# Where the mean over features is taken off: in the graph layer's input instead of at its output

### What is the reference?

```python
h = jnp.maximum(_layernorm(x, axis=-1), 0.0)          # x is 5120 x 64, adj is 5120 x 5120
u = par_u[0] * par_u[1] * (diag_u[:, None] * ego_u @ W_u) + ego_u     # ego is h: 2048 users
i = par_i[0] * par_i[1] * (diag_i[:, None] * ego_i @ W_i) + ego_i     # and 3072 items
e = jnp.concatenate([u, i], axis=0)
h = adj @ (adj.T @ e)
mu = jnp.mean(h, axis=-1, keepdims=True)
var = jnp.var(h, axis=-1, keepdims=True)
out = (h - mu) * jax.lax.rsqrt(var + LN_EPS) * ln_gamma + ln_beta + res   # res is the first h
return x + out
```

### What was edited?

The feature mean of `e` is subtracted on VectorE, in place, after strips 0 and 1 have been projected from the uncentred `e`. For those two strips TensorE multiplies both halves of `t` with a 128 x 64 matrix that adds the halves and removes the mean, twice side by side into a free bank, in place of the addition on VectorE; ScalarE spreads from that bank. With the result already centred, the squares are taken directly from `acc`, the variances are products of the squares with a two-column matrix of ones (`halves`), gamma (now one value per partition) is applied in the copy to SBUF, and the rows are turned by transposes. The core of the diff:

```diff
-        center = sb("center", [P, P])
-        center_gamma = sb("center_gamma", [P, P])
+        center = sb("center", [P, D])
+        halves = sb("halves", [P, 2])
...
+                def copy_whole(st):
+                    act.wait_ge(projected[st][LAST], TURN)
+                    s.copy(tT_hi[:, :], t_ps[:, st, 0:W]).then_inc(tT_hi_copied, 1)
+
+                def spread_centered(st):
+                    act.wait_ge(tT_centered, 2 * (st + 1))
+                    spread_rows(centered_banks[st])
...
-                copy_hi(0, 0)
+                copy_whole(0)
                 copy_quarter(0)
-                copy_quarter(1)
-                spread(0)
-                copy_quarter(2)
-                copy_quarter(3)
+                spread_centered(0)
+                for q in range(1, 4):
+                    copy_quarter(q)
                 move_last(0, 1, True)
-                copy_hi(0, 1)
-                spread(1)
+                copy_whole(1)
+                spread_centered(1)
...
+                def by_gamma(dst, src):
+                    return s.activation(dst, src, ACT.Copy, scale=gamma_sb)
+
+                def square_bank(a):
+                    if a == 0:
                         act.wait_ge(rows4_final, 2 * QUADRANTS)
+                    if a == 2:
+                        act.wait_ge(yT_copied, 2)
+                    s.activation(of_bank(sq1, a), acc[:, a, :].rearrange("p (r i) -> p r i", i=Q), ACT.Square)\
+                        .then_inc(squared1, 1)
...
+                act.wait_ge(last_final, 2)
+                s.activation(sq1[:, LAST, :], acc[:, LAST, :], ACT.Square).then_inc(last_squared1, 1)
+                by_gamma(yT[:, LAST, :], acc[:, LAST, :]).then_inc(yT_last_copied, 1)
                 root_y(0)
+                for a in range(QUADRANTS):
+                    square_bank(a)
+                for n in range(1, CHUNKS):
+                    root_y(n)
...
+                def center_e(c):
+                    dve.wait_ge(projected[1][c], TURN)
+                    v.reduce_sum(var1[:, c, :], tiles(e_sb, c), AX.X).then_inc(e_mean, 1)
+                    dve.wait_ge(e_mean, c + 1)
+                    v.scalar_tensor_tensor(out=tiles(e_sb, c), in0=var1[:, c, :].unsqueeze(2).to_broadcast([P, CHUNK, D]),
+                                           scalar=-1.0 / D, in1=tiles(e_sb, c), op0=ALU.mult, op1=ALU.add)\
+                        .then_inc(e_centered, 1)
...
-                add_halves(0, 0)
                 turn_chunk(0, 0, 3)
                 turn_t(0, 0)
                 dve.wait_ge(x_plus_h, CHUNKS)
                 for g in range(ROWS4):
                     turn_chunk(0, 1, g)
+                for c in range(CHUNKS):
+                    center_e(c)
                 turn_last(0, 1)
-                add_halves(1, 1)
                 turn_t(1, 1)
...
+                def copy_bank(a):
+                    if a == 2:
+                        dve.wait_ge(rows4_final, 2 * QUADRANTS)
+                    if a < 2:
+                        dve.wait_ge(squared1, a + 1)
+                    v.tensor_scalar(of_bank(yT, a), acc[:, a, :].rearrange("p (r i) -> p r i", i=Q), gamma_sb, None, ALU.mult)\
                         .then_inc(yT_copied, 1)
...
                 scale_y(0)
+                for a in (2, 3, 0, 1):
+                    copy_bank(a)
+                for n in range(1, CHUNKS):
+                    scale_y(n)
...
+                def center_t(st):
+                    pe.wait_ge(tT_hi_copied, st + 1)
+                    for n in range(2):
+                        t.matmul(centered_banks[st][0:D, n * W:(n + 1) * W], center[:, :], tT_hi[:, :], start=True, stop=True)\
+                            .then_inc(tT_centered, 1)
+
                 for q in range(4):
+                    if q == 1:
+                        pe.wait_ge(center_made, 2)
+                        center_t(0)
...
                 for c in range(CHUNKS - 1):
+                    pe.wait_ge(e_centered, c + 1)
                     project_chunk(1, 0, c)
+                    if c == 0:
+                        center_t(1)
                 apply(1, 0, 1)
+                pe.wait_ge(e_centered, CHUNKS)
                 project_chunk(1, 0, LAST)
...
-                def center_y(n):
+                def var_y(n):
                     c = ORDER[n]
                     for r in range(HALF):
-                        ins = t.matmul(y_banks[c][0][:, r * P:(r + 1) * P], yT[:, c, r * P:(r + 1) * P], center[:, :],
+                        ins = t.matmul(y_banks[c][1][:, 2 * r:2 * r + 2], sq1[:, c, r * P:(r + 1) * P], halves[:, :],
                                        start=True, stop=True)
-                    ins.then_inc(y_centered, 1)
+                    ins.then_inc(var1_made, 1)
-                def gamma_y(n):
+                def turn_y(n):
                     c = ORDER[n]
                     for r in range(HALF):
-                        ins = t.matmul(y_banks[c][1][:, r * P:(r + 1) * P], yT[:, c, r * P:(r + 1) * P],
-                                       center_gamma[:, :], start=True, stop=True)
-                    ins.then_inc(y_times_gamma, 1)
+                        ins = t.transpose(y_banks[c][0][:, r * P:(r + 1) * P], yT[:, c, r * P:(r + 1) * P], ident[:, :])
+                    ins.then_inc(y_turned, 1)
...
-                pe.wait_ge(yT_copied, QUADRANTS)
-                for n in range(1, CHUNKS + 1):
-                    if n < CHUNKS:
-                        if n == CHUNKS - 1:
-                            pe.wait_ge(y_scaled, 1)
-                        center_y(n)
-                    if n > 1:
-                        gamma_y(n - 1)
+                pe.wait_ge(squared1, QUADRANTS)
+                pe.wait_ge(y_scaled, 1)
+                for n in range(1, CHUNKS):
+                    var_y(n)
+                    if n == 1:
+                        pe.wait_ge(yT_copied, QUADRANTS)
+                    turn_y(n)
```

More of the change, by code:

```diff
@@ L76, in gnn_kernel @@
         ident = sb("ident", [P, P])
-        center = sb("center", [P, P])
-        center_gamma = sb("center_gamma", [P, P])
-        vectors = sb("vectors", [P, 2 * D + 4])
-        gamma_sb, beta_sb, par_sb = vectors[:, 0:D], vectors[:, D:2 * D], vectors[:, 2 * D:2 * D + 4]
+        center = sb("center", [P, D])
+        halves = sb("halves", [P, 2])
+        vectors = sb("vectors", [P, D + 8])
+        beta_sb, gamma_sb, par_sb = vectors[:, 0:D], vectors[:, D:D + 1], vectors[:, D + 4:D + 8]
         eps_sb = sb("eps_sb", [P, 1])
@@ L125, in gnn_kernel @@
         turn1 = ctx.enter_context(nc.psum_tensor("turn1", [P, 512], FP32))
-        y_banks = {LAST: (t_ps[:, 0, :], t_ps[:, 1, :]), 0: (acc[:, 0, :], acc[:, 1, :]), 1: (acc[:, 2, :], acc[:, 3, :]),
-                   2: (acc[:, LAST, :], turn1[:, :]), 3: (t_ps[:, 0, :], t_ps[:, 1, :])}
+        y_banks = {LAST: (t_ps[:, 0, :], t_ps[:, 1, :]), 0: (turn1[:, :], t_ps[:, 1, :]),
+                   1: (acc[:, LAST, :], acc[:, 1, :]), 2: (t_ps[:, 0, :], acc[:, 2, :]),
+                   3: (acc[:, 0, :], acc[:, 3, :])}
+        centered_banks = [acc[:, 2, :], turn1[:, :]]
         turn = [turn1, t_ps[:, 1, :]]
-        quarters = [acc[:, 0, :], acc[:, 1, :], turn1[:, :], acc[:, LAST, :]]
+        quarters = [acc[:, 0, :], t_ps[:, 0, :], turn1[:, :], acc[:, LAST, :]]
         x_landed = [sem(f"x_landed{c}") for c in range(CHUNKS)]
@@ L148, in gnn_kernel @@
         center_made = sem("center_made")
-        center_gamma_made = sem("center_gamma_made")
+        halves_made = sem("halves_made")
         w2_zeroed = sem("w2_zeroed")
@@ L174, in gnn_kernel @@
         tT_hi_copied = sem("tT_hi_copied")
+        tT_centered = sem("tT_centered")
         tT_made = sem("tT_made")
+        e_mean = sem("e_mean")
+        e_centered = sem("e_centered")
         tT_spread = sem("tT_spread")
@@ L183, in gnn_kernel @@
         yT_last_copied = sem("yT_last_copied")
-        y_centered = sem("y_centered")
         squared1 = sem("squared1")
+        last_squared1 = sem("last_squared1")
         var1_made = sem("var1_made")
         std1_made = sem("std1_made")
-        y_times_gamma = sem("y_times_gamma")
+        y_turned = sem("y_turned")
         y_scaled = sem("y_scaled")
@@ L209, in quadrant_copy, with of_bank @@
             return dst[:, :, :, u, :], src[:, :, :, a, :]
+        def of_bank(t, a):
+            return t[:, 0:ROWS4, :].rearrange("p g (r a i) -> p (g r) a i", a=QUADRANTS, i=Q)[:, :, a, :]
         def wait_move(engine, i, b, peeled):
@@ L259, in _ @@
                 gp.memset(ident[:, :], 0.0).then_inc(pool_order, 1)
-                gp.memset(center[:, :], 0.0).then_inc(pool_order, 1)
+                gp.memset(center[:, :], -1.0 / D).then_inc(pool_order, 1)
                 gp.memset(zero_sb[:, :], 0.0).then_inc(pool_order, 1)
+                gp.memset(halves[:, :], 0.0).then_inc(pool_order, 1)
                 pool.wait_ge(pool_order, 1)
@@ L264, in _ @@
```

(76 more changed lines are left out.)

### Where does the old version spend its time?

How to read it: one execution, slowest core, us unless ns; L and a number is a source line. 1 busy time by engine, 2 the same in 40 slices (tenths; PEclk the granted TensorE clock), 3 DMA queues, 4 the chain that set the end, 5 groups by cost and what they waited for, 6 DMA issues and landing times.

```text
span 387.7 us, 10754 instructions
## 1 busy us (share of the span) xinstructions
PE 376.2 (97%) x4510; PEld 202.1 (52%) x4510; DVE 274.8 (71%) x267; ACT 210.3 (54%) x415; POOL 154.0 (40%) x160
## 2 busy tenths in 40 slices
PE   6899999999999999999999999999999999999984
PEld 5764555554546354554546354555545364545354
DVE  5997664998757676877667687768777576877136
ACT  4833674767654828374563829274563729283032
POOL 3894632623624615516234160606233350615013
PEclk9999999999999999999999999999999999999999
DMA  7999999999999999999899989989898989000002
GB/s 229 352 348 348 350 349 350 350 350 348 349 349 348 348 348 348 348 315 326 282 315 296 314 293 310 299 257 328 277 319 290 313 295 319 20 0 2 2 29 108
DMA packets 106071, 107.78 MB, mean 278 GB/s; under 512 B 2377, under 2 KB 104777, under 8 KB 106057
## 3 DMA queue, kind: packets, MB, share of 16 engines
q1 hardware_dynamic: 105760, 107.55, 87.1%
q10 hardware_dynamic: 296, 0.02, 0.1%
HBM read 106.25 MB, written 1.31 MB: 277 GB/s over the span
## 4 chain that ended last, share of the span: by engine, by line
PE 94%; DVE 2%; ACT 1%; DMA 1%; issue 1%; ACTq 0%; POOL 0%; POOLq 0%
PE t_ps L665 44%; PE acc L683 37%; PE acc L695 9%; DMA at<-in_L_gnn_diag_i_dram 1%; PE acc L655 1%; PE acc L744 1%; ACT tT_q L408 1%; PE t_ps L744 1%; PE acc L751 0%; DVE a_in L584 0%; DVE at L489 0%; DVE a_in L599 0%; DVE a_in L604 0%; ACT at_last L414 0%; PE t_ps L751 0%
## 5 line engine op out<-in xcount | busy, mean ns | idle before, releaser
L531 DVE STREAM_TRANSPOSE at<-a_in 128x1024 f32<-128x1024 f32 x160 | 184.3, 1209 | 44.8 <-issue 23.2
L280 POOL TENSOR_TENSOR moved<-a_in,zero_sb 32x512 f32<-32x512 f32 x114 | 117.5, 1030 | 187.0 <-DMA a_in<-in_adj_dram 179.9
L665 PE MATMUL t_ps<-a_in,e_sb 128*64 128x256 f32 x1600 | 177.0, 380 | 0.0
L665 PEld LDWEIGHTS t_ps<-a_in,e_sb 128*64 128x64 f32 x1600 | 113.2, 137 | 69.5 <-issue 14.5
L683 PE MATMUL acc<-at,t_rep 32*64 32x512 f32 x2560 | 142.7, 590 | 0.3 <-DVE t_rep L551 0.3
L396 ACT COPY moved<-a_in 32x512 f32<-32x512 f32 x190 | 116.9, 615 | 20.9 <-DMA a_in<-in_adj_dram 16.5
L683 PEld LDWEIGHTS acc<-at,t_rep 32*64 32x64 f32 x2560 | 54.6, 132 | 85.9 <-issue 85.0
L408 ACT COPY tT_q<-tT_sb 32x256 f32<-32x256 f32 x160 | 64.5, 403 | 19.6 <-DVE tT_sb L544 16.2
L401 ACT COPY tT_hi<-t_ps 64x256 f32<-64x256 f32 x20 | 7.4, 368 | 105.9 <-PE t_ps L665 105.8
L536 DVE STREAM_TRANSPOSE at_last<-moved 128x2048 f32<-128x2048 f32 x19 | 43.0, 2263 | 3.5 <-POOL moved L280 3.5
L544 DVE TENSOR_TENSOR tT_sb<-t_ps,tT_hi 64x512 f32<-64x512 f32 x20 | 13.6, 679 | 36.5 <-ACT tT_hi L401 36.5
(11 more groups left out here) (71 smaller groups left out, 91.2 us busy)
## 6 DMA issues: line engine op xcount, KB each, us to landing
a_in<-in_adj_dram SPq DMA_DIRECT2D x100, 1024.0 KB, 8.8
resid<-in_x_dram SPq DMA_DIRECT2D x5, 256.0 KB, 4.8
out_dram<-a_in SPq DMA_DIRECT2D x5, 256.0 KB, 2.0
at<-in_L_gnn_W_u_dram SPq DMA_DIRECT2D x2, 16.0 KB, 3.6
at<-in_L_gnn_W_i_dram SPq DMA_DIRECT2D x2, 16.0 KB, 3.6
at<-in_L_gnn_par_u_dram ACTq DMA_DIRECT2D x1, 0.0 KB
at<-in_L_gnn_par_i_dram ACTq DMA_DIRECT2D x1, 0.0 KB
at<-in_L_gnn_diag_u_dram ACTq DMA_DIRECT2D x1, 8.0 KB, 4.1
```

The source lines that it names most:

```text
L280: gp.tensor_tensor(dst, src, zero, ALU.subtract).then_inc(last_moved[b], 1)
L531: v.transpose(dst, src).then_inc(turned[b][g], TURN // 2)
L665: ins = t.matmul(t_ps[o:o + D, b, 0:W], e_sb[:, c * CHUNK + r, :], a_in[:, slot, r, :], start=(c == 0 and r < 2), stop=(c == CHUNKS - 1 an ...
```

### How fast was the old version?

| | before |
|---|---|
| median of three runs | 389.8 us |
| the profiled execution, its own time | 389.55 us |
| its span in the profile | 387.7 us |
| TensorE matmuls busy | 376.2 us (97%) |
| VectorE busy | 274.8 us (71%) |
| ScalarE busy | 210.3 us (54%) |
| GpSimd busy | 154.0 us (40%) |
| HBM read | 106.25 MB |

### What did the forecast say?

TensorE was taken to bound the kernel from first strip to end; 1.4 - 0.6 + 1.2 - 3.2 = -1.2 us gave 388.6 us, 8 in 10 between 387.3 and 390.1.

### Faster or slower?

Slower: a run takes 1.0% more time than it did.

The changed kernel takes 393.81 us (median of four executions, 393.5 to 394.26) against 389.83 us: a ratio of 1.0105, 95% interval 1.0092 to 1.0117. The profiled execution took 394.26 us and its span is 392.1 us, against 387.7 us before. The forecast was 388.6 us, in a range up to 390.1.

What follows compares the result with a forecast made beforehand.

Steps and rivals of the forecast that it cites:

- the tail: Behind the last strip: four chunks at some 1.15 us each instead of 1.8; the stretch falls from 9.7 to 6.5 us, -3.2 us.
- TensorE bounds the kernel from the first strip to the end: Whole kernel: TensorE's work follows without a gap, so time added early or taken off the serial tail counts in full.
- Early matmuls: First two strips: two added matmuls per strip, 0.88 us a strip, partly swallowed by a 0.33 us wait; about +1.4 us.
- Rows of the last chunk inside the last strip: Middle of the last strip: two products of about 1.09 us become a two-column product and four transposes; about -0.6 us.
- The longer wait for squares: Behind the last strip: TensorE waits for four squares and two VectorE copies, about 2.6 us instead of 1.4; +1.2 us.
- The forecast's reason for a worse case: Tail: weight loads make two-column products cost 1.0 us a chunk and the squares' wait grows; 390.8 us, no separate chance given.
- a product with ones at full clock: In each of the tail's four chunks: 0.65 us, an estimate since it is limited by weight loads.
- The last addition: End of the tail: the last chunk's addition stays on the path at 1.02 us.

Runs made afterwards that it cites:

- the early part alone: The kernel before with the mean taken off e on VectorE and off the first two strips' t on TensorE, its end unchanged: 391.02 us, ratio 1.0037.

### Why was the prediction wrong?

The main cause: behind the last strip of the changed kernel TensorE's granted clock falls from 1.00 to 0.50 and stays there to the end, and the tail that was to become 3.2 us shorter became 2.0 us longer. Two things had to be undone to keep the clock, an idle wait of 2.61 us (1.37 before) and variance products (products of the squares with a matrix of ones) of only two columns. With the wait filled by 22 transposes and the products made 128 columns wide, and nothing else altered, the kernel took 389.36 us instead of 393.81 (0.9988 of the kernel before against 1.0105), with the clock at 0.998 to 1.0 in every execution.

The steps, one by one:

- That TensorE bounds the kernel from the first strip to the end, so that early time is paid in full: right. What was added ahead of the second strip's application, 1.66 us, stood at the last strip undiminished.
- Early matmuls, forecast +1.4 us: measured +1.66 us in the trace, and with the early part alone the kernel took 391.02 us, 1.0037 (1.0025 to 1.0048) of the time before. The miss lies in the first strip: its centring product took 1.05 us where 0.88 was assumed, and the four transposes behind it took 0.59 us where four had taken about 0.44, so the first strip cost 0.87 us net of TensorE's old wait and the second 0.79.
- Rows of the last chunk inside the last strip, forecast -0.6 us: measured -0.50 us (1.98 to 1.48). The old stretch was two products of 1.09 and 0.89 us, not of 1.09 us each.
- The longer wait for squares, forecast +1.2 us: measured +1.24 us, with the pattern foreseen (VectorE 1.42 us for two banks, then ScalarE 1.09 us for two squares).
- The tail, forecast 3.2 us shorter because "each of four chunks costs some 1.15 us": this step failed. A chunk took 2.45 us (the first 2.82), because the granted clock was 0.50 from 377.5 us to the end. The wait was priced as 1.2 us of delay and as nothing else, and the two-column products as cheap work; what both did to the clock was in no term. The forecast's reason for a worse case, dear weight loads and a longer wait, named the right instructions and the wrong mechanism.
- In the same step a smaller term was mis-sized: 0.65 us for a product with ones at full clock. It took 0.79 us behind another chunk, 0.1 us less than the 0.89 us of the same product with 128 columns, and 1.05 us straight behind the wait, so with its transposes (0.49) a chunk at full clock is about 1.3 us and not 1.15. The last addition made up a part of that: it took 0.69 us where 1.02 was kept. The Trainium skill, "TensorE: Matmul & The Clock Gate", section "LDWEIGHTS (loading the stationary operand)", gives a load's time by its columns alone, an estimate of 8 x 107 ns = 0.85 us for this product whatever it multiplies. The 0.79 us agrees roughly; the 1.50 us that the same product took at a granted clock of 0.50 does not, and there the measurement decides.

How the two causes share the loss: with only the wait filled, the kernel took 390.21 us; with only the products widened, 390.9 us. In the first the clock held through the wait and fell among the two-column products (profiled execution); in the second it fell around the wait and came back after 3 us of wide products. Neither alone gives steady times: executions of one kernel lay 3.0 and 2.4 us apart. The kernel before, given a wait of 2.56 us in place of 1.37, also fell to half clock in its profiled execution and recovered the same way. So the long wait can open the loss; with the wait filled by transposes the clock still fell among the narrow products and not among wide ones; and behind a fall the clock came back among wide products and did not among narrow ones. Whether the transposes that stand between the products have a part in this was not tried. Why some executions keep the clock and others of the same kernel don't was not settled. The Trainium skill, "TensorE: Matmul & The Clock Gate", Part 1, says of the clock's rise that its moment differs from run to run; the spread from 388.58 to 391.61 us with the wait filled would fit such a difference in the fall, but only one execution of each kernel was traced.

Without the half clock, with the wait filled and the products wide, the change is worth 0.1% (0.9988, 0.9979 to 0.9998), where 0.3% was forecast: the tail's gain of 2.6 us (9.70 to 7.14) is nearly used up by the 1.66 us early and the 1.24 us of wait, with 0.50 us won back inside the last strip.

### What carries over to other kernels?

When a change replaces dense TensorE work near the end by a wait and by products of a few columns, price that stretch at both clock levels (here 1.3 and 2.45 us a chunk), and look at the granted clock of the stretch before anything else in the new trace; here the half clock cost about 4.5 us (393.81 against 389.36), more than any other term. Where a wait can't be shortened, try useless transposes into a free bank together with a matrix of ones as wide as the array: 128 columns cost about 0.1 us more a chunk than two, and here only both together kept the clock (389.36 us; 390.21 with the transposes alone, 390.9 with the wide matrix alone). And on an engine that is busy without a gap, work moved from the end to the beginning isn't hidden there: its 1.66 us were paid in full.

### What did the runs show of the hardware that was not expected?

- A busy share of 100% in the records did not go with a full clock. In the changed kernel TensorE stood as busy from 378 to 388 us with products of two columns and short transposes between, and stayed at 0.50 all that time.
- The clock fell early in the idle time: TensorE's last product ended at 375.36 us, and the clock fell to 0.50 between 377.0 and 377.5 us. The kernel before was idle 1.37 us in that place and held 1.00. The delay was not the same elsewhere: in the kernel before with a wait of 2.56 us the clock fell about 2.4 us after TensorE's last product (373.97 to 376.4).
- VectorE's last addition, the same instruction on the same shapes, took 1.02 us in the kernel before and 0.69 us in the changed one. Before, GpSimd was adding until 384.63 us while it ran from 384.16; in the changed kernel GpSimd had ended at 387.83 us and it ran from 388.98. The other five traces go the same way: 1.02 us in the two in which GpSimd's addition overlapped it, 0.69 us in the three in which that had ended. The two with 1.02 us have the old end of the kernel and the three with 0.69 the new one, so that the overlap is the reason is likely but not shown.
